# Weights, parameters and the first panel of adj: one semaphore each, and a new order in the prologue

## What was changed

Each weight gets a semaphore of its own. ScalarE copies W_u as soon as that one is there and W_i only behind the clip of chunk 0. On ScalarE the copy of the parameters moves ahead of the square of chunk 1; on VectorE the variance of chunk 1 is summed ahead of taking product 0; on TensorE the rows of chunk 2 are flipped ahead of product 1 instead of behind it. The first panel of adj is loaded by 20 transfers of two tiles (512 KB), each with a semaphore, instead of ten of four tiles, and the first pass over it waits pair by pair; the counts that later panels wait for are adapted.

```diff
--- before.py
+++ after.py
@@ -95,7 +95,8 @@
         last_bank = [late[2], late[3]]
 
         x_in = [sem(f"x_in{c}") for c in range(CHUNKS)]
-        w_in = sem("w_in")
+        w_u_in = sem("w_u_in")
+        w_i_in = sem("w_i_in")
         par_in = sem("par_in")
         cleared = sem("cleared")
         ones_ready = sem("ones_ready")
@@ -106,6 +107,8 @@
         last_ready = sem("last_ready")
         diag_in = sem("diag_in")
         norm_in = sem("norm_in")
+
+        first_in = [sem(f"first_in{u}") for u in range(PAIRS)]
         adj_in = [[sem(f"adj_in{b}_{k}") for k in range(GROUPS)] for b in range(2)]
         eps_ready = sem("eps_ready")
         pool_step = sem("pool_step")
@@ -185,6 +188,10 @@
             def load_x(c):
                 sp.dma_start(xr[:, chunk(c), :], tiles_of(x_users, x_items, CHUNK * c, CHUNK)).then_inc(x_in[c], 16)
 
+            def load_first(u):
+                sp.dma_start(work[:, 0, 2 * u:2 * u + 2, :],
+                             tiles_of(adj_users, adj_items, 2 * u, 2)[:, :, 0:W]).then_inc(first_in[u], 16)
+
             def load(p, k):
                 sp.dma_start(work[:, p % 2, LOAD * k:LOAD * k + LOAD, :],
                              tiles_of(adj_users, adj_items, LOAD * k, LOAD)[:, :, W * p:W * p + W]
@@ -192,7 +199,9 @@
 
             for c in range(CHUNKS):
                 load_x(c)
-            for p in range(PANELS):
+            for u in range(PAIRS):
+                load_first(u)
+            for p in range(1, PANELS):
                 for k in range(GROUPS):
                     if p >= 2:
                         sp.wait_ge(step_done, 2 * (p - 2) + (1 if k < 2 * WIDE // LOAD else 2))
@@ -273,10 +282,10 @@
         @block.scalar
         def _(act):
             act.wait_ge(cleared, 1)
-            act.dma_start(w_two[0:D, 0, 0:D], W_u).then_inc(w_in, 16)
+            act.dma_start(w_two[0:D, 0, 0:D], W_u).then_inc(w_u_in, 16)
             act.dma_start(diag[:, 0:TU], diag_u.rearrange("(p t) -> p t", t=TU)).then_inc(diag_in, 16)
             act.dma_start(diag[:, TU:T], diag_i.rearrange("(p t) -> p t", t=TI)).then_inc(diag_in, 16)
-            act.dma_start(w_two[0:D, 1, 0:D], W_i).then_inc(w_in, 16)
+            act.dma_start(w_two[0:D, 1, 0:D], W_i).then_inc(w_i_in, 16)
 
             act.wait_ge(eps_ready, 1)
             nc.scalar.activation(fin[:, 0, 0, 0:1], eps[:], ACT.Sqrt)
@@ -301,17 +310,20 @@
                 nc.scalar.activation(hv[:, chunk(c), :], hv[:, chunk(c), :], ACT.Relu).then_inc(clipped, 1)
 
             square(0)
-            act.wait_ge(w_in, 2 * 16)
-            nc.scalar.copy(w_two[D:P, :, D:P], w_two[0:D, :, 0:D]).then_inc(w_copied, 1)
+            act.wait_ge(w_u_in, 16)
+            nc.scalar.copy(w_two[D:P, 0, D:P], w_two[0:D, 0, 0:D]).then_inc(w_copied, 1)
             for c in range(CHUNKS):
                 take_turned(c)
-                if c + 1 < CHUNKS:
-                    square(c + 1)
                 if c == 0:
                     act.wait_ge(par_spread, 1)
                     nc.scalar.copy(par[:].rearrange("p k n -> p (k n)"), spare[:, 0:4]).then_inc(par_ready, 1)
+                if c + 1 < CHUNKS:
+                    square(c + 1)
                 root(c)
                 clip(c)
+                if c == 0:
+                    act.wait_ge(w_i_in, 16)
+                    nc.scalar.copy(w_two[D:P, 1, D:P], w_two[0:D, 1, 0:D]).then_inc(w_copied, 1)
 
             def take_v(p):
                 act.wait_ge(pair_added, PAIRS * (p + 1))
@@ -414,8 +426,8 @@
             last.then_inc(gain_ready, 1)
             dve.wait_ge(gain_ready, 1)
             inverse(0)
+            var(1)
             take_product(0)
-            var(1)
             center_rows(3)
             inverse(1)
             take_product(1)
@@ -501,8 +513,8 @@
                 last.then_inc(rows_flipped, 1)
 
             def multiply(c):
-                if c == 0:
-                    pe.wait_ge(w_copied, 1)
+                if CHUNK * c in (0, TU):
+                    pe.wait_ge(w_copied, 1 if c == 0 else 2)
                 kind = 0 if CHUNK * c < TU else 1
                 pe.wait_ge(turned_ready, c + 1)
                 at_least(pe, product_taken, c - 1)
@@ -515,8 +527,10 @@
                 if first == 0:
                     at_least(pe, v_taken, p - 1)
                 for u in range(first, end):
-                    if 2 * u % LOAD == 0:
-                        pe.wait_ge(adj_in[p % 2][2 * u // LOAD], 16 * (p // 2 + 1))
+                    if p == 0:
+                        pe.wait_ge(first_in[u], 16)
+                    elif 2 * u % LOAD == 0:
+                        pe.wait_ge(adj_in[p % 2][2 * u // LOAD], 16 * (p // 2 + p % 2))
                     for t in range(2 * u, 2 * u + 2):
                         for h in range(2):
                             last = nc.tensor.matmul(v_sum[p % 2][D * h:D * h + D, 0:W // 2], e[:, t, :],
@@ -589,8 +603,8 @@
             nc.tensor.matmul(spare[:, 0:4], ones, par_row[:].rearrange("p k n -> p (k n)"), start=True,
                              stop=True).then_inc(par_spread, 1)
             multiply(0)
+            flip_rows(2)
             multiply(1)
-            flip_rows(2)
             multiply(2)
             for c in range(CHUNKS):
                 pe.wait_ge(e_ready, c + 1)
```

## The program it belongs to

```python
# x: (5120, 64), adj: (5120, 5120), first 2048 rows are users, the rest items
h = jnp.maximum(_layernorm(x, axis=-1), 0.0)
def _L0_gnn_ref(ego_embeddings, adj, W_u, diag_u, par_u, W_i, diag_i, par_i, ln_gamma, ln_beta):
    res = ego_embeddings
    ego_u, ego_i = ego_embeddings[:nu], ego_embeddings[nu:]
    u = par_u[0] * par_u[1] * (diag_u[:, None] * ego_u @ W_u) + ego_u
    i = par_i[0] * par_i[1] * (diag_i[:, None] * ego_i @ W_i) + ego_i
    e = jnp.concatenate([u, i], axis=0)
    h = adj @ (adj.T @ e)
    mu = jnp.mean(h, axis=-1, keepdims=True)
    var = jnp.var(h, axis=-1, keepdims=True)
    return (h - mu) * jax.lax.rsqrt(var + LN_EPS) * ln_gamma + ln_beta + res
return x + _L0_gnn_ref(h, adj, ...)
```

## The kernel as it stood

| | |
|---|---|
| time, median of 3 runs | 396.29 us (395.97 to 396.31) |
| the profiled execution: its own time, its span | 397.91 us, 396.1 us |
| TensorE matmuls busy | 376.5 us (95% of the span) |
| VectorE busy | 288.6 us (73%) |
| ScalarE busy | 59.5 us (15%) |
| GpSimd busy | 39.7 us (10%) |
| DMA | 108.39 MB, mean 274 GB/s |
| mean granted TensorE clock | 0.993 of full speed |
| chain that ended last, by engine | PE 91%, DVE 5%, DMA 1%, ACT 1% |

### One profiled run, no edit

The page is one execution under the profiler, slowest core; times in us unless marked ns, Lnnn a source line. Parts: engine busy times, 40 slices in busy tenths (PEclk is TensorE's granted clock), DMA queues, the critical chain, the costliest instruction groups (busy, mean ns, idle before and its releaser), DMA issues.

```text
span 396.1 us, 12418 instructions
## 1 busy us (share of the span) xinstructions
PE 376.5 (95%) x5826; PEld 222.4 (56%) x5826; DVE 288.6 (73%) x333; ACT 59.5 (15%) x155; POOL 39.7 (10%) x50
## 2 busy tenths in 40 slices
PE   3999699999999999999999999999999999998992
PEld 2766236644664565366446646644664575466881
DVE  4869719992986598298849848892985698298555
ACT  3430400040030004002200400030040004003211
POOL 4635900000000000000000000000000000000055
PEclk9999899999999999999999999999999999999998
DMA  8999999990997499399939957992996599200012
GB/s 258 390 386 382 386 387 387 387 362 18 389 386 285 167 387 386 127 328 386 349 104 390 387 188 265 387 387 60 393 387 253 201 388 387 92 2 2 5 56 79
DMA packets 55443, 108.39 MB, mean 274 GB/s; under 512 B 2368, under 2 KB 3392, under 8 KB 55392
## 3 DMA queue, kind: packets, MB, share of 16 engines
q1 hardware_dynamic: 54816, 107.49, 74.4%
q10 hardware_dynamic: 448, 0.05, 0.1%
q0 software_dynamic: 128, 0.07, 0.1%
HBM read 106.29 MB, written 1.31 MB: 272 GB/s over the span
## 4 chain that ended last, share of the span: by engine, by line
PE 91%; DVE 5%; DMA 1%; ACT 1%; ACTq 0%; issue 0%; POOL 0%; DVEq 0%; POOLq 0%
PE v_sum L522 42%; PE h_sum L551 32%; PE h_sum L578 9%; DVE work L390 3%; PE h_sum L510 2%; PE h_sum L565 2%; PE v_sum L565 2%; DMA w_two<-L_gnn_W_i_dram 1%; PE v_flip L530 1%; PE v_sum L622 1%; PE h_sum L622 1%; DVE fin L453 0%; DVE h_acc L449 0%; ACT v_rep L296 0%; PE v_flip L647 0%
## 5 line engine op out<-in xcount | busy, mean ns | idle before, releaser
L390 DVE STREAM_TRANSPOSE work<-work 128x1024 f32<-128x1024 f32 x200 | 227.5, 1205 | 0.0
L522 PE MATMUL v_sum<-work,e 128*64 128x256 f32 x1600 | 178.4, 382 | 0.0
L522 PEld LDWEIGHTS v_sum<-work,e 128*64 128x64 f32 x1600 | 113.4, 137 | 64.4 <-issue 10.0
L551 PE MATMUL h_sum<-work,v_rep 32*64 32x512 f32 x2304 | 127.3, 594 | 3.0 <-DVE work L390 3.0
L551 PEld LDWEIGHTS h_sum<-work,v_rep 32*64 32x64 f32 x2304 | 50.2, 133 | 75.5 <-issue 72.3
L403 DVE TENSOR_TENSOR h_acc<-h_sum,h_acc 128x512 f32<-128x512 f32 (+1 forms) x64 | 31.2, 550 | 72.1 <-PE h_sum L551 59.5
L318 ACT COPY v_t<-v_sum 128x256 f32<-128x256 f32 x10 | 3.7, 372 | 262.4 <-PE v_sum L522 262.4
L269 POOL TENSOR_TENSOR work<-work,gamma 128x512 f32<-128x512 f32 x4 | 5.1, 1274 | 332.4 <-DVE work L463 332.4
L578 PE MATMUL h_sum<-work,v_rep 32*64 32x256 f32 x1280 | 37.3, 377 | 0.0
L578 PEld LDWEIGHTS h_sum<-work,v_rep 32*64 32x64 f32 x1280 | 28.6, 131 | 7.6 <-issue 3.5
L332 ACT COPY v_rep<-v_flip 32x256 f32<-32x256 f32 x80 | 29.1, 364 | 1.2
(11 more groups left out here) (84 smaller groups left out, 124.6 us busy)
## 6 DMA issues: line engine op xcount, KB each, us to landing
work<-adj_dram SPq DMA_DIRECT2D x100, 1024.0 KB, 13.3
xr<-x_dram SPq DMA_DIRECT2D x5, 256.0 KB, 4.8
out_dram<-xr SPq DMA_DIRECT2D x8, 128.0 KB, 1.8
out_dram<-xr SPq DMA_DIRECT2D x1, 256.0 KB, 2.0
gamma<-L_gnn_ln_gamma_dram POOLq DMA_DIRECT2D x1, 32.0 KB, 5.0
beta<-L_gnn_ln_beta_dram POOLq DMA_DIRECT2D x1, 32.0 KB, 5.1
w_two<-L_gnn_W_u_dram ACTq DMA_DIRECT2D x1, 16.0 KB, 3.4
par_row<-L_gnn_par_u_dram POOLq DMA_DIRECT2D x1, 0.0 KB, 3.9
```

What stands on the lines that cost most here:

```text
L390: nc.vector.transpose(pair, pair).then_inc(pair_turned, 1)
L522: last = nc.tensor.matmul(v_sum[p % 2][D * h:D * h + D, 0:W // 2], e[:, t, :], work[:, p % 2, t, W // 2 * h:W // 2 * h + W // 2], start=t ...
L551: last = nc.tensor.matmul(h_sum[g][D * h:D * h + D, 0:WIDE * SQ].rearrange("d (b t r) -> d b t r", b=2, r=SQ), v_rep[SQ * g:SQ * g + SQ, s ...
```

## Measured

Run time went down by 1.1%.

The changed kernel took 392.01 us, the median of 4 executions (391.82 to 392.57); the kernel before took 396.3 us beside it (395.97 to 397.57). The ratio is 0.9888, with a 95% interval of 0.9864 to 0.9912: faster by 4.3 us, more than the range of the prediction allowed. The profiled executions, 397.91 us before and 392.14 us after, lie 5.8 us apart, as their spans do (396.1 and 390.3 us).

The account below looks back on a forecast made before the run. The prediction took a chain of latencies, from the weights' copy through products and VectorE's turns to the first wide step, as the bound. 1.8 us plus about 0.3 for pace gave 394.2 us, with 8 chances in 10 between 392.9 and 395.7.

Parts of the forecast that it names:

- the 1.8 us forecast for the chain: Prologue up to product 2: product 2 at about 12.8 instead of 14.64 us, a gain of 1.8 us.
- The forecast of the start: Product 0 on TensorE: with W_u copied by about 6.2 us, it starts at 7.90 instead of 9.34 us, gaining 1.44.
- that of product 2: TensorE, chunk 2 flipped ahead of product 1 and ScalarE's queue reordered: product 2 at about 12.8 instead of 14.64 us.
- The term for the pace: Products on TensorE: faster matmul pace coming sooner wins up to 0.9 us more; about 0.3 us entered the sum.
- The loads by pairs add nothing: Panel 0 loads: last rows there at about 34 us, TensorE asks at about 35, so no gain.
- The twelve turns stay: VectorE after its last product: twelve turns of 1.13 us each still lead to the first wide step.
- The sum of 2.1 us: Whole kernel: 1.8 us from the earlier product 2 plus about 0.3 for the pace, giving 394.2 us.

## Review

### Why the gain was 4.3 us and not 2.1

**The main cause of the outcome: about 2.4 of the 4.3 us are long executions of the kernel before, with a late fast pace and a clock that fell, which the changed kernel no longer has; the rest is a shorter chain.** The change takes idle time of TensorE out of the prologue and ahead of the first wide step. The kernel before is not one time but a spread. Of 54 executions beside the experiments, 21 had a mean granted TensorE clock of 0.995 or more and took 393.85 us in the median; 33 had 0.993 or 0.994 and took 396.66 us. The changed kernel never showed less than 0.995 in 12 executions and took 391.8 to 393.1 us. Against the better executions of before, the gain is 1.3 to 1.8 us (393.85 less 392.52 and 392.01), which is a shorter chain; the rest of the median's 4.3 us (396.3 less 393.85) is that the executions at the lower clock are gone. Two profiles at the fast pace and the full clock show the same: the order of before with the first panel loaded by pairs (393.73 us) and the changed kernel (392.20 us) have product 2 at 13.66 and 11.90 us and the first wide step at 40.08 and 38.58 us, 1.5 us apart. So the 1.8 us forecast for the chain was about right when like is compared with like.

**The forecast of the start held, that of product 2 was too cautious.** It said that product 0, which needs only W_u, can start as soon as the parameter matmul ends, 1.44 us earlier. In the profiles it went from 9.34 to 7.43 us, which is 1.91 us; 0.32 us of that is that the first flips began at 5.01 instead of 5.33 us, which differs from execution to execution (5.00 to 5.60 us over all profiles). Product 2, with its rows flipped ahead of product 1 and ScalarE's queue reordered, was forecast at 12.8 instead of 14.64 us; ScalarE had its rows copied at 11.60 and 11.79 us in the two profiles of the changed kernel, and it started at 11.70 and 11.90 us, about 1 us earlier than forecast. With both weights again copied at once, and all else as changed, the kernel took 394.64 us: the early copy of W_u is worth 2.1 to 2.6 us, the larger of the two parts that were taken back alone, and more than the start that it moves. It also closes the first of the idle times, and without it 5 of 10 executions showed a clock below 0.995 again.

**The term for the pace was the step that failed.** The forecast put 0.3 us into the sum, at most 0.9, for matmuls that become fast sooner, and treated the slow pace of the profile before as the kernel's own. In that profile products 0 and 1 took 3.76 us, product 2 took 2.07 and the first addition 2.79 us; in the changed kernel product 0 took 2.06, products 1 and 2 together 2.70 and the addition 1.95 us, so 8.62 us became 6.71. Another execution with the order of before, with only the loads by pairs added, ran product 2 in 1.16 us and reached the first wide step at 40.08 instead of 42.82 us. The pace is thus a matter of the single execution: with the order of before TensorE stood idle for 1.1 to 1.45 us ahead of product 0 and 0.69 to 1.0 us ahead of product 2, and the fast pace was there for product 2, at 13.66 and 13.75 us, in two executions and only behind the first addition, which ended at 19.4 us, in a third. In the changed kernel the first of these gaps is gone, and the first addition ran at the fast pace in both executions profiled. There the pace still differs, but within some room: in one TensorE worked without a gap, and product 1 began at the slow pace; in the other it was fast by 9.12 us and then stood idle for 0.42 and 0.60 us waiting for ScalarE, and the first addition came at 12.76 and 12.96 us all the same. Filling those two gaps of the kernel before with matmuls of no use, and moving nothing, gave a median of 394.05 us against 395.67 (ratio 0.9975, interval 0.9946 to 1.0004), and 2 of 10 executions at the lower clock instead of 21 of 35. That supports that the gaps delay the fast pace; by the ratio it is not shown, and three profiles with these gaps, two of them fast early, say that gaps alone do not fix the moment.

**A second clock term was not in the sum at all.** In the profile of before TensorE stood idle from 39.85 to 42.82 us, the granted clock then was 0.50 (1.2 GHz, half of 2.4) for stretches of the first wide step, and that step took 15.38 us; after the change it starts 0.55 us after the last work, at a clock of 1.00, and takes 13.99 us. That the clock falls for this idle time is shown by the runs: with that idle time of the kernel before filled with twelve matmuls, 12 of 12 executions had a clock of 0.997 or more, where before beside it had 12 of 19 at 0.993 or 0.994. It did not make that kernel clearly faster (395.65 against 396.28 us, ratio 0.9997, interval 0.9968 to 1.0026): in the execution profiled the filler outlasted the wait by about 0.8 us (an estimate from two timelines), and it leaves the prologue as it was. The fallen clock by itself is 1.39 us of a long execution. Between the profile of before and that of the same order with the panel loaded by pairs, 4.2 us apart in their spans (396.1 and 391.9 us), the other 2.74 us are the later start of the first wide step, for the most part from the late pace. The Trainium skill, "TensorE: Matmul & The Clock Gate", Part 1: The HAM clock gate, says that the array runs at half rate until it has been kept busy and again after idle time, and that the moment differs between runs because the watch is not tied to the kernel's start. The runs agree: product 2, eight matmuls, took 2.07 us in one execution and 1.16 us in another with the same order, and the clock fell in the long wait. The record does not show it in the prologue, though: the granted clock is given as 1.00 there while the matmuls take nearly twice their later time, so the early pace must be read from the durations.

**"The loads by pairs add nothing" was wrong, and for a reason.** The forecast had the last rows of panel 0 land at about 34 us and TensorE ask for them at about 35. They landed at 35.77 us, and TensorE, 4.7 us ahead at product 4, asked for them sooner: it waited 1.6 us in all for loads between 29.9 and 35.8 us. With the first panel by fours again and all else as changed the kernel took 393.33 us, and its wide step started 0.99 us later (39.35 against 38.36 us). In the kernel before, where the turns end last, the same loads alone changed nothing (396.03 us, ratio 0.9998). So this part is worth about 1 us, but only on top of the earlier products; the two kernels it is read from did not run side by side.

**"The twelve turns stay" held, but they no longer end alone.** In the changed kernel the turns that the wide step needs were done at about 38.0 us (an estimate: the last 16 turns began at 24.41 us and took 18.13 us, and it needs twelve of them), and the first copy of v at 38.22 us, for a start at 38.36. More speed in the products alone would from here on meet the loads of panel 0; that is argued from this timeline, not run.

**The reference of the forecast.** The profile it was worked out from took 397.91 us, 1.6 us over the median of 396.29 us, and showed both the late pace and the fallen clock. Its rows are those of a long execution, and the terms of pace and clock, which were largest there, were the ones left small or out. The sum of 2.1 us was read from these rows but taken off the median (396.3 less 2.1 is 394.2 us); taken off the profile's own time it would have given 395.8 us.

Three things stay open. How much each of the three moved orders (parameters, variance, flips) brings was not tried alone; all of them with the pairs, but without the early copy, left about 1 us. How the early pace fell out in each execution is known only for those that were profiled. And whether the early gaps themselves bring the late pace, or only go with it, is supported by the runs (2 of 10 low clocks with the gaps filled, 5 of 10 with one put back, none of 12 in the changed kernel) but not settled.

### What to carry to other kernels

An idle time of TensorE near the start can cost more than its length. Here it went with matmuls that stayed slow for longer; the longer prologue made the next wait longer (2.98 instead of 1.82 us), and in that wait the clock fell. Before an effect of one or two microseconds is forecast from one profile, compare its own time with the spread of the others and see by the granted clock and by the same matmul's duration at two places which kind of execution it is. A finer load is worth something only once the engine that takes it is ahead of it, so cost it in the changed order and not in the old one.

### What the runs showed of the hardware

- The kernel before spread from 393.46 to 398.15 us over 54 executions on one core; with the idle time ahead of the first wide step filled it was narrower (394.25 to 396.95 us over 12), and the changed kernel spread over 1.3 us (391.82 to 393.12 over 12).
- The granted clock fell to 0.50 in the 3.0 us of idle time before the first wide step (the mean of the stretch from 42 to 43 us is already 0.64, and work began again at 42.82), and it did not fall in the 0.6, 1.5 or 1.8 us of idle time there in the other profiles.
- In the prologue of the kernel before the recorded clock is 1.00 at either pace: eight 128x128 f32 matmuls took 2.07 us at 14.64 us and 1.16 us at 21.83 us. A record of 1.00 there did not mean full speed.
- A pair of panel 0 took 1.08 us of TensorE when each was waited for and 0.98 us (1.95 us for two) back to back.
